# Parameter loads on GpSimd's queue, preparation ahead of the patch sums, expert maxima a step later, weight rounding later in a loop step

**Trace summary.** How to read it: one execution, slowest core, us unless ns; L and a number is a source line. 1 busy time by engine, 2 the same in 40 slices (tenths; PEclk the granted TensorE clock), 3 DMA queues, 4 the chain that set the end, 5 groups by cost and what they waited for, 6 DMA issues and landing times.

```text
span 1516.0 us, 34491 instructions
## 1 busy us (share of the span) xinstructions
PE 1337.7 (88%) x11551; PEld 1122.6 (74%) x11551; DVE 1008.8 (67%) x2322; ACT 879.8 (58%) x1610; POOL 732.0 (48%) x824
## 2 busy tenths in 40 slices
PE   2868788889988888999986989999979999999996
PEld 1868467667766667777774667777768999999995
DVE  2656688889987889899964577754434545555553
ACT  1212477777877777788855444455535655656563
POOL 1000376777666667777761055500014656566563
PEclk9978799999998999999988999999999999999998
DMA  8765313333223232222112222323322232322331
GB/s 202 192 169 149 105 33 99 117 110 97 88 90 104 86 115 78 78 78 78 63 63 91 83 91 77 94 90 99 98 86 73 79 89 86 86 83 88 88 87 26
DMA packets 111971, 143.50 MB, mean 95 GB/s; under 512 B 12656, under 2 KB 91069, under 8 KB 111718
## 3 DMA queue, kind: packets, MB, share of 16 engines
q1 hardware_dynamic: 96936, 109.60, 24.2%
q0 software_dynamic: 11968, 29.86, 7.0%
q10 hardware_dynamic: 2944, 2.42, 0.8%
HBM read 95.11 MB, written 48.45 MB: 95 GB/s over the span
## 4 chain that ended last, share of the span: by engine, by line
PE 50%; DVE 24%; DMA 8%; issue 7%; ACT 4%; POOL 3%; SPq 1%; ACTq 1%; DVEq 0%; POOLq 0%
PE ps L1839 11%; PE ps L1790 7%; DMA arena<-in_L_ffn_W_dram 5%; PE ps L1640 4%; PE ps L1859 3%; PE ps L1860 3%; PE ps L1861 3%; DVE arena L1233 3%; PE ps L1605 2%; PE ps L1803 2%; PE ps L1805 2%; PE ps L1804 2%; DVE arena L1158 2%; DVE arena L1243 2%; DVE arena L1249 2%
## 5 line engine op out<-in xcount | busy, mean ns | idle before, releaser
L1531 DVE SCALAR_TENSOR_TENSOR arena<-arena,g_scale 128x512 f16<-128x512 f32 x159 | 119.3, 750 | 135.6 <-ACT arena L1019 135.6
L814 POOL DMA_INDIRECT arena<-ffn_rows,arena x106 | 109.3, 1031 | 187.3 <-DMA ffn_rows<-arena 155.2
L1016 ACT ACTIVATE arena<-ps,inv_h 128x512 f32<-128x512 f32 x159 | 107.3, 675 | 157.1 <-PE ps L1839 157.1
L1839 PE MATMUL ps<-arena,w_all 128*128 128x256 f16 x1590 | 186.5, 275 | 1.9 <-DVE arena L1541 1.9
L1491 DVE SCALAR_TENSOR_TENSOR arena<-arena,g_scale 128x768 f16<-128x768 f32 (+1 forms) x90 | 92.8, 1039 | 129.1 <-ACT arena L1006 129.1
L1839 PEld LDWEIGHTS ps<-arena,w_all 128*128 x1590 | 155.1, 98 | 22.7 <-issue 2.3
L822 POOL DMA_INDIRECT out_dram<-arena x106 | 107.4, 1013 | 126.8 <-DVE arena L1547 108.6
L1790 PE MATMUL ps<-arena,w_all 128*128 128x384 f16 (+1 forms) x900 | 158.0, 328 | 10.7 <-DMA arena<-n_cols 10.6
L1003 ACT ACTIVATE arena<-ps,inv_h 128x768 f32<-128x768 f32 (+1 forms) x90 | 79.9, 888 | 148.9 <-PE ps L1790 148.9
L531 POOL TENSOR_TENSOR arena<-arena 128x768 f32<-128x768 f32 x60 | 130.9, 2201 | 56.5 <-DVE arena L1258 56.5
L1859 PE MATMUL ps<-w_all,arena 128*128 x636 | 156.5, 246 | 1.0 <-DVE arena L1547 1.0
(11 more groups left out here) (270 smaller groups left out, 3439.5 us busy)
## 6 DMA issues: line engine op xcount, KB each, us to landing
ffn_rows<-arena SPq DMA_DIRECT2D x30, 576.0 KB, 3.6
arena<-in_txt_dram SPq DMA_DIRECT2D x128, 96.0 KB
arena<-in_L_ffn_W_dram SPq DMA_DIRECT2D x18, 576.0 KB, 5.9
w_all<-in_x_dram SPq DMA_DIRECT2D x16, 588.0 KB
n_cols<-arena SPq DMA_DIRECT2D x30, 288.0 KB, 2.9
arena<-n_cols SPq DMA_DIRECT2D x30, 288.0 KB, 3.1
ffn_rows<-arena SPq DMA_DIRECT2D x29, 289.5 KB, 2.6
arena<-ffn_rows SPq DMA_DIRECT2D x29, 288.0 KB, 2.9
```

The costliest lines, as they stand in the source:

```text
L1531: dve.scalar_tensor_tensor(g_lo[t.par][:, cs, :], g32[i].rearrange("p (c t) -> p c t", c=2), g_scale[:, 0:1], g_hi[t.par][:, cs, :], ALU.m ...
L1839: last = nc.tensor.matmul(o, W[0:n, bass.ds(e, 1), c * P:(c + 1) * P], r, start=m == 0, stop=m == 4)
```

**Timings so far.**

| | value |
|---|---|
| median of 3 runs | 1517.05 us (1512.66 to 1524.87) |
| the profiled execution | 1517.76 us, span 1516.0 us |
| busy share of the span | PE 88%, PEld 74%, DVE 67%, ACT 58%, POOL 48% |
| chain that ended last | PE 50%, DVE 24%, DMA 8%, issue 7%, ACT 4% |
| first 160 us | the patch stage |
| first patch transposes on PE | at about 10 us, then PE idle from about 20 to 36.5 us |
| 70 to 80 us | PE busy 0.23 us, DVE 6.86 us, granted clock 0.77, 231 GB/s |

**Reference program.**

```python
h = patch_embed(x, tok_W, tok_b)                 # 16 images, 196 patches of 768 pixels, to 192 channels
h = concatenate([h, txt], axis=1)                # + 512 text positions: 708 positions x 16
h = h + mamba(layernorm(h), W_in, conv_w, conv_b, dt_bias, A_log, D, norm_w, W_out)
xt = layernorm(h)                                # 11328 tokens
prob = softmax(xt @ Ws + bs)                     # 9 experts
out_e = gelu(xt @ W1[e] + b1[e]) @ W2[e] + b2[e]
h = h + mix(out_0, out_best, prob)               # expert 0 for all, the routed expert by its probability
```

**Patch.** The 22 parameter loads that ACT issued ahead of its first work are issued by GpSimd, after the same wait. The four bias rows get a semaphore of their own. In the patch stage DVE runs `besides(n)` after the cut and before the patch sums, each piece one step later in number, and the maxima of expert e two steps after step e (one more than before), with its load one step later; the maxima of the last two experts are taken at the ends of loop steps -1 and 0. PE's waits for the router's scales stand between the two halves of the patch matmuls. In the loop the experts' scales are formed later, the rounding of the experts takes steps 4 to 21, and ACT's two W1 roundings stand after the moves of the turned x and no longer ahead of `tanh(2)`.

```diff
-        SPLIT_END = 2 * EXPERTS + 2
+        SPLIT_END = 2 * EXPERTS + 4
@@ high_of, low_of
-            return n // 2 - 1 if isinstance(n, int) and 2 <= n < SPLIT_END and n % 2 == 0 else None
+            return n // 2 - 2 if isinstance(n, int) and 4 <= n < SPLIT_END and n % 2 == 0 else None
...
@@ SP, patch_step and step
-                at_least(sp, mx_done, s.n)
-                load_stage(s.n)
+                if s.n > 0:
+                    at_least(sp, mx_done, s.n - 1)
+                    load_stage(s.n - 1)
...
-                if group.n == 0:
-                    sp.wait_ge(mx_done, EXPERTS)
-                    load_stage(0)
+                if group.n in (-1, 0):
+                    sp.wait_ge(mx_done, EXPERTS + group.n)
+                    load_stage(EXPERTS - 1 if group.n < 0 else 0)
@@ GpSimd (the same 22 lines are taken out of ACT, there as act.)
+            pool.wait_ge(ld_pix[1], 16)
+            pool.dma_start(tok_b_bc[:, :], tok_b.rearrange("(a d) -> a d", a=1).to_broadcast([P, D])).then_inc(ld_tb, 16)
+            for dst, rows_ in ((Wa, W_in[0:DK0, :]), (Wb[0:DK1], W_in[DK0:D, :]), (Wb[DK1:P], W_in[DK0:D, :])):
+
+                pool.dma_start(dst[:, 0:768], rows_[:, 0:768]).then_inc(ld_w, 16)
...
+            pool.dma_start(conv_bc, conv_w.rearrange("(a c) k -> a (c k)", a=1).to_broadcast([P, 2048])).then_inc(ld_w, 16)
+            pool.dma_start(Wo[:, :, :], W_out.rearrange("(c p) d -> p c d", p=P)).then_inc(ld_w, 16)
...
+            pool.dma_start(b2_in[:, :], b2.rearrange("e f -> (e f)").rearrange("(p c) -> p c", c=B2R)).then_inc(ld_b, 16)
@@ ACT
             def besides(n):
-                if n == 1:
+                if n == 2:
                     act.wait_ge(ld_w, 16 * N_SMALL_LOADS)
                     act.activation(neg_A[:, :], small_in[:, 0:6], ACT.Exp).then_inc(prep_a, 1)
-                if n == 7:
+                if n == 8:
                     bias_rows()
...
@@ ACT, loop step: the block stood ahead of tanh(2)
                     move_split(xAC, xDD, xE, t1_ev)
+                e = high_of(group)
+                if e is not None:
+                    act.wait_ge(ld_stage, 64 * (EXPERTS + e + 1))
...
+                    act.activation(W1A[:, e, :], stage[:, 0:D_FF], ACT.Identity, scale=scale[:, 2:3])
+                    act.activation(W1D[:, e, :], stage[:, D_FF:2 * D_FF], ACT.Identity, scale=scale[:, 2:3])
                 move_y(0)
                 move_y(1)
@@ DVE, besides: fold_in 1 -> 2, fold_out and largest_in 2 -> 3, largest_of_all 3 -> 4, spread_top 4 -> 5,
@@ scales and the router's split 5 -> 6 with round_up of W_in, rest_a 6 -> 7, rest_b 7 -> 8
@@ DVE, patch_step
                     for u in range(2):
                         move_pixels(s, u)
+                besides(s.n)
                 if valid(prv, 8):
...
-                if s.n > 0:
-                    largest_expert(s.n - 1)
-
-            patch_pipeline(dve, patch_step, besides)
+                if s.n > 1:
+                    largest_expert(s.n - 2)
+
+            patch_pipeline(dve, patch_step)
@@ DVE, loop step
-                if isinstance(group.n, int) and group.n == 1:
-                    expert_scales()
...
+                if isinstance(group.n, int) and group.n == 1:
+                    spread_top(LG_BANK, 1)
+                if isinstance(group.n, int) and group.n == 2:
+                    expert_scales()
                 silu(3)
-                if isinstance(group.n, int) and group.n == 0:
-                    spread_top(6, 1)
...
                 if isinstance(group.n, int) and group.n == -1:
+                    largest_expert(EXPERTS - 2)
+                if isinstance(group.n, int) and group.n == 0:
                     largest_weights()
@@ PE, patch_step: the waits stood ahead of the step's transposes, at steps 4, 5 and 6
+                if s.n == 5:
+                    pe.wait_ge(mx_v, MX_FIRST)
+                    pe.wait_ge(emb_v, 2 * 4)
+                    top_of(slice(0, 2), 7)
+                if s.n == 6:
+                    pe.wait_ge(emb_v, 2 * 5)
+                    spread_out(7)
...
                     for b in range(2):
+                        if s.n == 5 and b == 1:
+                            pe.wait_ge(sc_b, 1)
+                        if s.n == 6 and b == 1:
+                            pe.wait_ge(sc_v, 1)
```

More of the change, by code:

```diff
@@ L320, in build_kernel @@
         ld_pw = sem("ld_pw")
+        ld_bias = sem("ld_bias")
         ld_tb = sem("ld_tb")
@@ L493, in high_of @@
             n = group.n
-            return n // 2 - 1 if isinstance(n, int) and 2 <= n < SPLIT_END and n % 2 == 0 else None
+            return n // 2 - 2 if isinstance(n, int) and 4 <= n < SPLIT_END and n % 2 == 0 else None
         def low_of(group):
             n = group.n
-            return n // 2 - 1 if isinstance(n, int) and 2 <= n < SPLIT_END and n % 2 == 1 else None
+            return n // 2 - 2 if isinstance(n, int) and 4 <= n < SPLIT_END and n % 2 == 1 else None
         def common_pipeline(eng, step):
@@ L725, in _ @@
                       allow_small_or_imprecise_dtypes=True).then_inc(prep_g, 1)
+            pool.wait_ge(ld_pix[1], 16)
+            pool.dma_start(tok_b_bc[:, :], tok_b.rearrange("(a d) -> a d", a=1).to_broadcast([P, D])).then_inc(ld_tb, 16)
+            for dst, rows_ in ((Wa, W_in[0:DK0, :]), (Wb[0:DK1], W_in[DK0:D, :]), (Wb[DK1:P], W_in[DK0:D, :])):
+                pool.dma_start(dst[:, 0:768], rows_[:, 0:768]).then_inc(ld_w, 16)
+                pool.dma_start(dst[:, PROJ:IN_W], rows_[:, 768:896]).then_inc(ld_w, 16)
+                pool.dma_start(dst[:, 768:PROJ], rows_[:, 896:902]).then_inc(ld_w, 16)
+            cb = conv_b.rearrange("(a c) -> a c", a=1)
+            pool.dma_start(in_bias[:, 384:768], cb[:, 0:384]).then_inc(ld_w, 16)
+            pool.dma_start(in_bias[:, PROJ:IN_W], cb[:, 384:512]).then_inc(ld_w, 16)
+            pool.dma_start(in_bias[:, 768:PROJ], dt_bias.rearrange("(a c) -> a c", a=1)).then_inc(ld_w, 16)
+            pool.dma_start(small_in[:, 0:6], A_log.rearrange("(a c) -> a c", a=1).to_broadcast([P, 6])).then_inc(ld_w, 16)
+            pool.dma_start(D_bc[:, :], D_skip.rearrange("(a c) -> a c", a=1).to_broadcast([P, 6])).then_inc(ld_w, 16)
+            pool.dma_start(conv_bc, conv_w.rearrange("(a c) k -> a (c k)", a=1).to_broadcast([P, 2048])).then_inc(ld_w, 16)
+            pool.dma_start(Wo[:, :, :], W_out.rearrange("(c p) d -> p c d", p=P)).then_inc(ld_w, 16)
+            pool.dma_start(ws_in[:, 0:EXPERTS], Ws[0:DK0, :]).then_inc(ld_w, 16)
+            for i in range(2):
+                pool.dma_start(ws_in[i * DK1:(i + 1) * DK1, EXPERTS:2 * EXPERTS], Ws[DK0:D, :]).then_inc(ld_w, 16)
+            pool.dma_start(bs_in[:, :], bs.rearrange("(a c) -> a c", a=1)).then_inc(ld_w, 16)
+            pool.dma_start(nw, norm_w.rearrange("(c p) -> p c", p=P), allow_slow_non_contiguous=True).then_inc(ld_w, 16)
+            pool.dma_start(b1_in[:, :], b1.rearrange("e f -> (e f)").rearrange("(p c) -> p c", c=B1C)).then_inc(ld_b, 16)
+            pool.dma_start(b2_in[:, :], b2.rearrange("e f -> (e f)").rearrange("(p c) -> p c", c=B2R)).then_inc(ld_b, 16)
             def power(src, dst, sem_, group, scale, ready, count, times=1.0):
@@ L869, in bias_rows @@
                 for r in range(2):
-                    act.dma_start(WiE[DK1 + r:DK1 + r + 1, :], in_bias_h[:, r, :]).then_inc(ld_w, 16)
-                    act.dma_start(WsE[DK1 + r:DK1 + r + 1, :], bs_h[:, r * EXPERTS:(r + 1) * EXPERTS]).then_inc(ld_w, 16)
+                    act.dma_start(WiE[DK1 + r:DK1 + r + 1, :], in_bias_h[:, r, :]).then_inc(ld_bias, 16)
+                    act.dma_start(WsE[DK1 + r:DK1 + r + 1, :], bs_h[:, r * EXPERTS:(r + 1) * EXPERTS]).then_inc(ld_bias, 16)
             def patch_step(s):
@@ L952, in step @@
                     act.activation(xn_h[:, :, 0:D], xn32, ACT.Copy).then_inc(xhi_done, 1)
[L953 to L962, removed]
                 tanh(2)
@@ L981, in step @@
                     move_split(xAC, xDD, xE, t1_ev)
+                e = high_of(group)
+                if e is not None:
+                    act.wait_ge(ld_stage, 64 * (EXPERTS + e + 1))
+                    act.wait_ge(sc_v, SC_ALL)
+                    if e == 0:
+                        act.wait_ge(pad_zeroed, 32)
+                        act.wait_ge(st_emb[0], 16 * 8)
+                        act.wait_ge(st_emb[1], 16 * 8)
+                    act.activation(W1A[:, e, :], stage[:, 0:D_FF], ACT.Identity, scale=scale[:, 2:3])
+                    act.activation(W1D[:, e, :], stage[:, D_FF:2 * D_FF], ACT.Identity, scale=scale[:, 2:3])
                 move_y(0)
@@ L1128, in besides @@
             def besides(n):
-                if n == 1:
+                if n == 2:
                     fold_in()
-                if n == 2:
+                if n == 3:
                     fold_out()
                     largest_in()
-                if n == 3:
+                if n == 4:
```

(34 more changed lines are left out.)

**Estimate beforehand.** The prediction took loads as the new limit of the patch stage and DVE's and PE's busy time as limiting the loop's rounding pairs. Its terms summed as 1517 - 7 - 12 - 12 = 1486 us, range 1465 to 1506.

**After the run.** New time over old: 0.966, so faster.

The changed kernel takes 1463.97 us (median, 1463.12 to 1466.62) against 1514.86 us for the kernel before in the same runs: a ratio of 0.966 (95% interval 0.962 to 0.969), about 51 us. The forecast was 1486 us with a range of 1465 to 1506.

What follows compares the result with a forecast made beforehand.

Steps and rivals of the forecast that it cites:

- both stages that were named: Patch stage and the loop steps that round experts: the change acts there, the last two stages stay as they are.
- the load move: Patch stage: with GpSimd issuing the parameter loads, ACT's first move starts at about 20 to 25 us; 7 us.
- the loop term: Nine expert roundings in the loop: at most 4.2 us a pair can go, 1.4 us counted times 9; 12 us.
- What DVE limits: Loop rounding pairs: DVE busy 37.1 of 44 us, its low parts stay, so a pair falls only to about 42.
- Maxima a step later and preparation ahead of the sums: Patch stage: later maxima and PE's mid-step waits take most of a 10 us stall and some later cost; 12 us.
- the terms of the patch stage: Patch stage: 7 us for the earlier first move, 12 us for later maxima and PE's waits in the middle of a step.
- The two maxima moved into loop steps -1 and 0: Loop steps -1 and 0: about 3 us each, offset by the last load's wait that ends the patch stage; no net.
- The way to the other side: Patch stage: GpSimd lands parameters much later, stalling every later step; 30 us lost against 12 won, 1535 us; slower 0.05.

**Why the prediction was wrong.**

The forecast was 1486 us, 31 us down; the kernel came to 1464, 51 us down and 1 us below the range. The direction was right, and both stages that were named gave the time. The sizes were off.

**Main cause of the measured outcome.** Two stages gave nearly equal parts. The patch stage ends 25 us earlier (DVE's first silu, which opens the loop, at 136.4 instead of 161.5 us), and the nine pairs of loop steps that round experts take 368.4 instead of 389.5 us. In the loop the cause is where ScalarE's two W1 roundings stand: with them put back ahead of tanh(2) and all else as changed, the kernel took 1490.4 us against 1464.0, and the nine pairs 392.1 us against 368.4. In the patch stage it is three parts. The kernel before with the load move alone took 1511.3 us, a ratio of 1.000 (0.996 to 1.005), and its first silu stood at 157.8 us. With the preparation ahead of the patch sums and TensorE's waits in the middle of a step as well, it stood at 148.0 us, and that kernel, with the loop as changed, took 1477.6 us. With expert loads and maxima a step later too, which is the whole change, it stood at 136.4. That is 3.7, 9.8 and 11.6 us; four kernels with the same patch stage had it at 134.8 to 138.0, so each of these figures is good to 2 or 3 us.

**The step that failed: the loop term, 12 us forecast, 21 between the kernels and 24 when the roundings are put back.** It went wrong twice. The prediction took as upper bound the 4.2 us by which a pair of rounding steps (43.6 us) exceeded a plain pair (39.4). That plain pair, from 595.56 to 634.91 us, was the first behind the roundings, and the next one takes 37.7; its end in the trace of the kernel before:

```profile
672.59 0.68 DVE arena L1283 x2
```

So 5.9 us a pair could go. Then it cut the 4.2 to 1.4 us, since DVE was busy 37.1 and PE 38.9 of 44 us. That read PE's busy time as work. An even step of before kept PE busy 21.0 us at a mean granted clock of 0.85, and as many matmuls take 17.7 us at 1.00. Busy time at the lower level, 1.2 instead of 2.4 GHz, came with the delay that the change took away: of the 23.7 us that putting the roundings back costs in these steps, PE's busy time is 13.7 (349.9 against 336.2 us for 2593 matmuls) and the rest is idle time. The Trainium skill, "TensorE: Matmul & The Clock Gate", section "Part 1: The HAM clock gate", says that the default state of the array's clock is throttled and that activity releases it. The trace agrees as to two levels: in the kernel with the roundings put back the same pair of matmuls takes 0.49 us ahead of a wait of 2.17 us at the logits and 0.85 us behind it.

**What the clock costs by itself** was not varied in a run, but the kernel before shows it in part. In seven of its nine even rounding steps PE waited 2.0 to 2.9 us at the logits. Five of them ran at 0.82 to 0.86 and took 23.2 to 25.6 us; the other two, with waits of 2.23 and 2.37 us, ran at 1.00 and took 21.0 and 21.3. So the length of that wait alone does not decide whether the clock falls, and what else does stays open. It also makes the loop's gain differ from one execution to another: the same loop as before, in the kernel with the load move alone, had three such slow steps and took 383.2 us for its nine pairs.

**The cause inside the step was not split.** The prediction put the 2 us wait for the load and the 1.8 us of rounding side by side, as if each cost its length. Neither does. With the wait alone ahead of tanh(2) the kernel took 1467.2 us, with the work alone there 1466.3, with both 1490.4. A delay of 2 us is taken up (PE waited 0.37 us at the logits, the clock stayed at 1.00, the step took 19.3 us); one of 3.8 us is not (23.6 us, clock 0.86). Within the kernel with both, the six steps that had wait and work took 23.0 to 24.9 us, the three that had the work alone 18.4 to 19.2. In that kernel the shortest delay that was not taken up was 3.3 us, 1.5 of wait and 1.8 of work; what one between 2 and 3.3 us costs was not measured.

**What DVE limits was right in kind.** Its low parts stay, and the odd steps grew from 21.2 to 22.7 us in the mean, which gives back part of the 3.9 us won in each even step. PE's waits for DVE at one place in the odd steps grew from 10.6 to 17.5 us over the nine, and all nine odd steps ran at a granted clock of 0.92 or 0.93, where seven of nine had 0.98 or more: part of the time at the lower level moved there and did not go. A pair came to 40.9 us and not to 42.

**The load move, 7 us forecast, came to 3.7 alone and 8.7 with the rest in place.** The prediction had PE's transposes ready at about 20 us and the first move start at 20 to 25. They were ready sooner, the second set in the kernel before by 16.4 us, and PE stood idle from there to 36.5:

```profile
14.23 2.19 PE L1593 MATMUL ps<-ident,w_all 84*128 84x84 f32 x14 [2.14 <-DVE arena L1053]
```

With GpSimd issuing, ScalarE's first move stood at 11.5 instead of 34.8 us. So the start came 23 us earlier and not 10, and still the move alone gave 3.7 us at the first silu and nothing that can be measured in all: the first expert load then took 20.27 us among the pixels, and DVE's maxima waited for it. With everything else of the change in place the move is worth 8.7 us at the first silu and 11 us in all (1475.2 us with the loads back on ScalarE, 1464.0 with them on GpSimd). The prediction added this term as if it were independent. The Trainium skill, "DMA: Bandwidth & Descriptors", section "Issuing engines are not separate DMA queues", says that issuing from another engine only saves issue time, as all share the same 16 engines. The trace agrees: from 20 to 30 us they were busy to a share of 1.01 before and 0.98 after, at 210 and 226 GB/s, while the issue time that ended at 33.5 us on ScalarE is what went.

**Maxima a step later and preparation ahead of the sums, 12 us forecast, came to 16.4 with the loads left on ScalarE** (first silu at 161.5 us in the kernel before, 145.1 in the changed kernel with its loads on ScalarE) **and to 21.4 with them on GpSimd** (157.8 against 136.4). The stage's end is not free of them: the last things ahead of the first silu are still an expert load of 6.53 us and its maxima. Together the terms of the patch stage came to 25 us and not to 19.

**A term left out.** The two maxima moved into loop steps -1 and 0 cost nothing net, as forecast: the lead is 25.2 us at the first silu and 26.1 at step 1. But forming the experts' scales later had no term. Besides the nine rounding pairs, the kernel before has step 1 and steps 20 and 21 up to step 22, together 61.9 us, and the changed kernel steps 1 to 3, together 56.2. Step 1, which formed the scales before, fell from 21.8 us to 15.9; step 2, which does part of that now, takes 22.7 at a granted clock of 0.85. No run isolates these 5.7 us.

**The way to the other side** was that GpSimd would land the parameters too late. It did not: it had issued all 22 by 26.2 us, where ScalarE was done at 33.5, and DVE's first folding of W_in ran at 42.3 us, before the maxima of the first expert at 47.3.

**What to carry to other kernels.**

Before taking an engine's busy time in a window as a floor, read the granted clock beside it: TensorE's busy time at a low clock can be partly the effect of the stall that a change removes, and go with it. Delays ahead of an instruction that feeds TensorE should be summed and set against the slack there, since each part alone may be free where the sum is not. In a stage of transfers with a consumer right behind each, try an earlier start together with a consumer moved off the wait: here the start alone, 23 us earlier, gave 3.7 us; put in last, it gave 8.7, and the later maxima 11.6.

**What the runs showed of the hardware.**

Two ScalarE delays of about 2 us each, nearly free one at a time (2 to 3 us in the whole kernel), cost about 2.6 us a pair of steps together (392.1 against 368.4 us over nine pairs), and more than half of that appears as longer busy time of the same matmuls (349.9 against 336.2 us), the slow steps at a mean granted clock of 0.79 to 0.86. PE waits of nearly one length (2.25 and 2.23 us, two even steps of the kernel before) were followed by the lower clock level in one step, which took 23.4 us at 0.85, and not in the other, which took 21.0 at 1.00. And 22 DMA issues on GpSimd took 0.5 to 1.1 us each, where the last two on ScalarE held its queue for 5.56 and 2.11 us in the kernel before and for 4.60 and 0.42 in the changed kernel with the loads on ScalarE.
